# First attention block of a two-layer kernel rebuilt: queries and keys projected directly in turned form, scores computed twice, maxima added as contraction rows, softmax sums by matmuls with ones

### Which function is being tuned?

```python
# layer 0: x (64,128,160), context (64,120,96), 20 heads of 8
h1 = ln(x, n1_g, n1_b)
x = attn(h1, h1, q1, k1, v1, o1_w, o1_b, 20) + x        # self
h2 = ln(x, n2_g, n2_b)
x = attn(h2, context, q2, k2, v2, o2_w, o2_b, 20) + x   # cross
h3 = ln(x, n3_g, n3_b)
a, g = split(h3 @ ff_w1 + ff_b1, 2)
x = (a * gelu(g)) @ ff_w2 + ff_b2 + x

def attn(x, ctx, wq, wk, wv, wo, bo, heads):
    q, k, v = x @ wq, ctx @ wk, ctx @ wv                # split into heads
    a = softmax(einsum('bhid,bhjd->bhij', q, k) * dh ** -0.5)
    return einsum('bhij,bhjd->bhid', a, v) @ wo + bo
# layer 1: cross attentions with 8 heads of 20, an output projection, a residual
```

### What does the change do?

Both attentions of the block work on "pairs" of head groups, five pairs for two items (40 pairs in all; the fifth holds heads 16 to 19 of both items). For one pair:

- q and k are projected with the head channels on the partitions, so that no stack is turned; the operands are plain float32 instead of split fp32r halves.
- First scores: two matmuls of 512 columns (64 rows of the array each, at rows 0 and 64) against keys spread over four blocks by GpSimd; VectorE takes the maxima of 1024 columns at once.
- Two matmuls of 128 columns (`join_max`) set the negated maxima into spare contraction rows of the queries; VectorE spreads the result over four blocks.
- Second scores, turned (keys on the partitions): again two matmuls of 512 columns on 64 rows each. ScalarE does one exponential of 1024 columns, without bias or sum, straight into the operand of the weighted sum. The exponentials are no longer turned.
- The weighted sum takes 32 float32 matmuls of 128 columns for the first 16 heads of one item: 16 with values, 16 with ones, which give the sums. The fifth pair takes 16 for two items. VectorE takes reciprocals of the sums and multiplies.

Buffers, weights layouts and loads, and the points where the feed-forward layer's first tiles are put in follow from that; the feed-forward's `f`, `gate` and `hT_low` get buffers of their own. The core of the diff:

```diff
+ATTENTION_PIECES = [("wq", 512), ("wk", 512), ("wv", D), ("wo", D), ("wo_tail0", D), ("wo_tail1", D)]
+SELF_TAIL_PIECES = [("wq", 512), ("wk", 512), ("wv", D)]
+CROSS_TAIL_PIECES = [("wq", 512)]
+MARK_PIECES = [("mask", 4), ("ones_rows", 1), ("ones", 128)]
...
+        M.self_w.load(sp, d)
+        sp.wait_ge(tails_zeroed, 2)
+        M.self_t.load(sp, d)
+        M.marks.load(sp, d)
         load_x(sp, 1)
...
-    wqs = (sb("wqs_self", [128, 3 * D], F32R), sb("wqs_cross", [128, D], F32R))
-    norm = Norm(nc, ctx, M, "a")
-    hT, hsT = sb("hT", [128, N]), sb("hsT", [128, N], F32R)
-    qs, ks = sb("qs", [N, H * 32], F32R), sb("ks", [N, H * 32], F32R)
-    qT, kT = sb("qT", [128, 2, GROUPS, N], F32R), sb("kT", [128, 2, GROUPS, N], F32R)
-    kB = sb("kB", [128, 2, 4, N], F32R)
-    negmax = sb("negmax", [128, H])
-    p, pT = sb("p", [N, 2, 5, 512]), sb("pT", [128, 5, 512])
-    sums = sb("sums", [N, 2, H])
-    rec, rec_wide = sb("rec", [N, H]), sb("rec_wide", [N, 256])
-    recT, aT = sb("recT", [128, 256]), sb("aT", [128, 256])
-    v, vpad = sb("v", [128, 2, D]), sb("vpad", [128, 2, H, 32])
...
+    qT, kT = sb("qT", [128, SLOTS, N]), sb("kT", [128, SLOTS, N])
+    kB, qB = sb("kB", [128, 2, 4, N]), sb("qB", [128, 2, 4, N])
+    negmax = sb("negmax", [N, 2, 2, 64])
+    pT, vpad = sb("pT", [128, 4, 1024]), sb("vpad", [128, 4, H, 32])
+    rec = sb("rec", [128, N])
+    aT, aT_tail = sb("aT", [128, 4, N]), sb("aT_tail", [128, 2, N])
...
+    def pair_items(n):
+        d, s = divmod(n, SLOTS)
+        return (2 * d, 2 * d + 1) if s == TAIL else (2 * d + s // 2,)
...
+        def place_blocks(n):
+            pool.wait_ge(qk_ready, n + 1)
+            if n >= 2:
+                pool.wait_ge(s1_done, n - 1)
+            nk = pair_keys(n)
+            pool.tensor_tensor(kB[:, n % 2, :, 0:nk], kT[:, n % SLOTS, 0:nk].unsqueeze(1).broadcast_to([128, 4, nk]),
+                               mask.unsqueeze(2).broadcast_to([128, 4, nk]), ALU.mult).then_inc(kB_ready, 1)
...
+        def copy_qk(n):
+            act.wait_ge(qk_done, n + 1)
+            if n >= SLOTS:
+                act.wait_ge(s2_done, n - SLOTS + 1)
+            nk = pair_keys(n)
+            act.activation(qT[:, n % SLOTS, :], QK[:, 0:N], ACT.Copy)
+            act.activation(kT[:, n % SLOTS, 0:nk], QK[:, N:N + nk], ACT.Identity, bias=ones_rows).then_inc(qk_ready, 1)
...
+        def exps(n):
+            act.wait_ge(s2_done, n + 1)
+            if n >= 4:
+                d, s = divmod(n - 4, SLOTS)
+                act.wait_ge(pv_done, 3 * d + s // 2 + 1)
+            nk = pair_keys(n)
+            act.activation(pT[0:nk, n % 4, :], S2[0:nk, :], ACT.Exp, scale=scale).then_inc(p_ready, 1)
...
+        def order(i, d, phase):
+            at(exps, i, PAIRS)
+            at(copy_qk, i + 4, PAIRS)
+            if phase == 0:
+                at(copy_hT, 2 * d + 2, J)
+            elif phase == 1:
+                at(copy_v, 2 * d + 1, J)
+            elif phase == 2:
+                at(copy_hT, 2 * d + 3, J)
+            elif phase == 4:
+                at(copy_v, 2 * d + 2, J)
...
+        def reduce_max(n):
+            dve.wait_ge(s1_done, n + 1)
+            if n >= 2:
+                dve.wait_ge(t_done, n - 1)
+            nk = pair_keys(n)
+            src = S1[:, :].rearrange("p (a m n) -> p a m n", a=2, m=4)[:, :, :, 0:nk]
+            dve.tensor_reduce(negmax[:, n % 2, :, 32:36], src, AX.X, ALU.max, negate=True).then_inc(max_ready, 1)
+        def place_queries(n):
+            dve.wait_ge(t_done, n + 1)
+            if n >= 2:
+                dve.wait_ge(s2_done, n - 1)
+            dve.tensor_tensor(qB[:, n % 2, :, :], QM[:, 0:N].unsqueeze(1).broadcast_to([128, 4, N]),
+                              mask.unsqueeze(2).broadcast_to([128, 4, N]), ALU.mult).then_inc(qB_ready, 1)
...
+        def divide(w):
+            d, part = divmod(w, 3)
+            dve.wait_ge(pv_done, w + 1)
+            if part < 2:
+                j, rows, sums = 2 * d + part, 128, PV[:, N:2 * N]
+                if j >= 4:
+                    dve.wait_ge(o_done, j - 3)
+                to = aT[:, j % 4, :]
+            else:
+                rows, sums = 64, PV[64:128, 0:N]
+                if d >= 2:
+                    dve.wait_ge(o_done, 2 * d - 2)
+                to = aT_tail[0:64, d % 2, :]
+            dve.reciprocal(rec[0:rows, :], sums).then_inc(rec_ready, 1)
+            dve.wait_ge(rec_ready, w + 1)
+            dve.tensor_tensor(to, PV[0:rows, 0:N], rec[0:rows, :], ALU.mult).then_inc(a_ready, 1)
...
-        def exps(j, c):
-
-            u = j % 2
-            act.wait_ge(s_reduced, 5 * j + c + 1)
-            if j >= 2:
-                act.wait_ge(p_turned, 5 * (j - 2) + c + 1)
-                if c == 0:
-                    act.wait_ge(rec_ready, j - 1)
-            nk = keys(j)
-            for k, n in enumerate(heads(c)):
-                last = act.activation(p[:, u, c, 128 * k:128 * k + nk], score_bank(j, c)[:, 128 * k:128 * k + nk], ACT.Exp,
-                                      bias=negmax[:, 4 * c + k:4 * c + k + 1], accum_out=sums[:, u, n:n + 1])
-            last.then_inc(p_ready, 1)
...
+        def project_qk(n):
+            s, items = n % SLOTS, pair_items(n)
+            cross = items[0] // B
+            W, T = weights[cross], tails[cross]
+            if n in (0, PAIRS // 2):
+                pe.wait_ge(W.loaded, 16)
+                pe.wait_ge(T.loaded, 16)
             if cross:
                 pe.wait_ge(M.ctx_loaded, 16)
-                last = pe.matmul(QKV[0:NC_, D:3 * D], M.ctxT[:, j % B, :], W.piece("wkv", C), start=True, stop=True)
-            last.then_inc(qkv_done, 1)
-
-        def turn_stack(j, part):
-            pe.wait_ge(low_ready, 2 * (j + 1))
-            if j >= 1:
-                pe.wait_ge(turned_copied, 3 * j + PART_ORDER.index(part))
-                if part == 0 and j + 1 < J:
-
-                    pe.wait_ge(hT_ready, 2 * (j + 2))
-            blocks = [[(qs, g, g) for g in range(4)], [(ks, g, g) for g in range(4)], [(qs, 4, 0), (ks, 4, 1)]][part]
-            for src, g, at in blocks:
-                rows = N if src is qs else keys(j)
-                last = pe.transpose(turn_bank(j, part)[:, 128 * at:128 * at + rows], src[0:rows, 128 * g:128 * g + 128].bitcast(F32),
-                                    M.ident[0:rows, 0:rows])
-            last.then_inc(turned, 1)
-
-        def scores(j, c):
-            u = j % 2
-            if 5 * j + c >= 3:
-                pe.wait_ge(p_ready, 5 * j + c - 2)
-            if c == 0:
-                pe.wait_ge(turned_copied, 3 * (j + 1))
-            bank, nk = score_bank(j, c), keys(j)
-            if c == 4:
-                pe.wait_ge(blocks_ready, j + 1)
-                last = pe.matmul(bank[:, :], qT[:, u, 4, :], kB[:, u].rearrange("p k n -> p (k n)"), start=True, stop=True)
+            pe.wait_ge(hT_ready, items[-1] + 1)
+            if n >= 1:
+                pe.wait_ge(qk_ready, n)
+            kinds = (2, 3) if s == TAIL else (s % 2,)
+            ends = (0, len(items) - 1)
+            for which, out in (("wq", QK[:, 0:N]), ("wk", QK[:, N:N + pair_keys(n)])):
+                for e, (j, kind) in enumerate(zip(items, kinds)):
+                    cols = slice(128 * kind, 128 * kind + 128)
+                    if cross and which == "wk":
+                        last = pe.matmul(out, W.piece("wk", C)[:, cols], M.ctxT[:, j % B, :], start=(e == ends[0]),
+                                         stop=(e == ends[1]))
+                        continue
+                    pe.matmul(out, W.piece(which)[:, cols], hT[:, j % 4, 0, :], start=(e == ends[0]), stop=False)
+                    last = pe.matmul(out, T.piece(which)[:, cols], hT[:, j % 4, 1, :], start=False, stop=(e == ends[1]))
+            last.then_inc(qk_done, 1)
...
+        def scores1(n):
+            pe.wait_ge(kB_ready, n + 1)
+            if n >= 1:
+                pe.wait_ge(max_ready, n)
+            nk = pair_keys(n)
+            for a in range(2):
+                rows = slice(64 * a, 64 * a + 64)
+                last = pe.matmul(S1[:, 512 * a:512 * a + 512].rearrange("p (m n) -> p m n", m=4)[:, :, 0:nk],
+                                 qT[rows, n % SLOTS, :], kB[rows, n % 2, :, 0:nk], start=True, stop=True,
+                                 tile_position=(64 * a, 0))
+            last.then_inc(s1_done, 1)
+        def join_max(n):
+            pe.wait_ge(max_ready, n + 1)
+            if n >= 1:
+                pe.wait_ge(qB_ready, n)
+            pe.matmul(QM[:, 0:N], M.ident[:, :], qT[:, n % SLOTS, :], start=True, stop=False)
+            pe.matmul(QM[:, 0:N], negmax[:, n % 2, :, :].rearrange("p a c -> p (a c)"), M.ident[:, :], start=False,
+                      stop=True).then_inc(t_done, 1)
...
+        def scores2(n):
+            pe.wait_ge(qB_ready, n + 1)
+            if n >= 1:
+                pe.wait_ge(p_ready, n)
+            nk = pair_keys(n)
+            for a in range(2):
```

(148 more changed lines are left out.)

516 lines of the change are left out of this document (188 added, 328 removed).

### What does the profiler show before the change?

How to read it: one execution, slowest core, us unless ns; L and a number is a source line. 1 busy time by engine, 2 the same in 40 slices (tenths; PEclk the granted TensorE clock), 3 DMA queues, 4 the chain that set the end, 5 groups by cost and what they waited for, 6 DMA issues and landing times.

```text
span 346.2 us, 8225 instructions; the slowest of 8 cores (338.3 to 346.2 us)
## 1 busy us (share of the span) xinstructions
PE 321.9 (93%) x2624; PEld 240.2 (69%) x2624; DVE 228.6 (66%) x611; ACT 240.0 (69%) x1099; POOL 136.1 (39%) x307
## 2 busy tenths in 40 slices
PE   0389999999999999999999969999999999999995
PEld 0156766777677777777777647878877777877674
DVE  1755657988889888888888644422366666666673
ACT  1018748998899988899988934321687777777771
POOL 6651212744556566555634477113211330222000
PEclk9999999999999999999999989999999999999997
DMA  6970000000000000000000000000000000000000
GB/s 149 291 265 1 3 1 2 3 6 2 2 2 2 3 1 3 1 2 2 4 0 2 3 1 0 2 0 2 1 1 2 11 12 0 12 11 1 9 11 22
DMA packets 3370, 7.34 MB, mean 21 GB/s; under 512 B 416, under 2 KB 2592, under 8 KB 3072
## 3 DMA queue, kind: packets, MB, share of 16 engines
q1 hardware_dynamic: 3328, 6.81, 6.8%
HBM read 6.16 MB, written 0.66 MB: 20 GB/s over the span
## 4 chain that ended last, share of the span: by engine, by line
PE 91%; DVE 3%; DMA 2%; ACT 2%; issue 1%; SPq 0%; DVEq 0%; ACTq 0%
PE bank L637 14%; PE bank L624 11%; PE bank L657 8%; PE bank L607 7%; PE bank L1352 5%; PE bank L1349 5%; PE bank L1365 4%; PE bank L590 3%; PE bank L938 3%; PE bank L1402 3%; DMA X<-in_x 2%; PE bank L620 2%; PE bank L1324 2%; PE bank L923 2%; PE bank L1435 2%; PE bank L1422 1%
## 5 line engine op out<-in xcount | busy, mean ns | idle before, releaser
L416 ACT ACTIVATE p_a<-bank,negmax_a 128x128 f32<-128x128 f32 (+1 forms) x320 | 112.2, 393 | 10.1 <-DVE negmax_a L489 10.0
L416 ACT ACTIVATION_READ_ACCUMULATOR p_a<-bank,negmax_a 128x1 f32 x320 | 75.6, 236 | 0.0
L489 DVE TENSOR_REDUCE negmax_a<-bank 128x4 f32<-128x512 f32 (+1 forms) x80 | 53.2, 666 | 6.2 <-PE bank L624 3.4
L637 PE MATMUL bank<-ident,p_a 128*128 128x128 f32 (+1 forms) x320 | 54.3, 295 | 0.3 <-ACT pT_a L425 0.3
L1137 ACT ACTIVATE p_l<-bank,negmax_l 128x116 f32<-128x116 f32 (+1 forms) x128 | 44.5, 354 | 7.7 <-DVE negmax_l L1203 6.6
L1203 DVE TENSOR_REDUCE negmax_l<-bank 96x2 f32<-96x256 f32 (+1 forms) x64 | 26.3, 410 | 28.4 <-PE bank L1349 15.4
L624 PE MATMUL bank<-kT_a,qT_a 32*128 32x128 f32 (+1 forms) x256 | 44.5, 300 | 0.0
L624 PEld LDWEIGHTS bank<-kT_a,qT_a 32*128 32x128 f32 x256 | 35.4, 201 | 12.4 <-issue 12.2
L637 PEld LDWEIGHTS bank<-ident,p_a 128*128 128x128 f32 (+1 forms) x320 | 35.0, 144 | 12.9 <-issue 10.1
L657 PE MATMUL bank<-pT_a,vpad_a 128*32 128x128 f32 (+1 forms) x640 | 34.8, 291 | 0.0
L425 ACT ACTIVATE pT_a<-bank 128x512 f32<-128x512 f32 (+1 forms) x48 | 30.2, 630 | 6.1 <-PE bank L637 6.1
(11 more groups left out here) (179 smaller groups left out, 717.7 us busy)
## 6 DMA issues: line engine op xcount, KB each, us to landing
ff_pack_sb<-in_ff_pack SPq DMA_DIRECT2D x1, 1685.0 KB, 15.1
last_pack_sb<-in_last_pack SPq DMA_DIRECT2D x1, 1360.0 KB, 18.2
self_pack_sb<-in_self_pack SPq DMA_DIRECT2D x1, 640.0 KB, 9.4
VEC<-in_vectors SPq DMA_DIRECT2D x1, 640.0 KB, 11.9
out<-yt_l SPq DMA_DIRECT2D x8, 80.0 KB, 1.6
X<-in_x SPq DMA_DIRECT2D x1, 480.0 KB, 8.2
cross_pack_sb<-in_cross_pack SPq DMA_DIRECT2D x1, 480.0 KB, 10.9
ctxT<-in_ctxT SPq DMA_DIRECT2D x1, 360.0 KB, 10.3
```

Of the source, the lines that this page charges most:

```text
L416: last = act.activation(p[:, u, c, 128 * k:128 * k + nk], score_bank(j, c)[:, 128 * k:128 * k + nk], ACT.Exp, bias=negmax[:, 4 * c + k:4 * ...
L489: dve.tensor_reduce(negmax[:, 4 * c:4 * c + 4], src, AX.X, ALU.max, negate=True).then_inc(s_reduced, 1)
L637: last = pe.transpose(PT[(u + c) % 2][0:nk, 128 * k:128 * k + N], p[:, u, c, 128 * k:128 * k + nk], M.ident[:, :])
```

### What were the times without the change?

| | |
|---|---|
| median of 3 runs | 343.43 us (341.71 to 347.41) |
| profiled execution | span 346.2 us, core 2 (the other cores 338.3 to 340.2) |
| TensorE busy | 321.9 us (93%), 2624 matmuls |
| VectorE, ScalarE, GpSimd busy | 228.6, 240.0, 136.1 us |
| chain that ended last | TensorE 91% of the span |
| granted TensorE clock of core 2 | 0.989 |

### What did the forecast say?

The prediction took TensorE to bound the block: 13.5 instead of 10.6 us an item over 16 items gives 46 us more, about 4 come back, so some 42 more: 385 us, range 350 to 418.

### Faster or slower?

The kernel now needs 8.7% more time.

The rebuilt kernel takes 374.13 us (median; 373.66 to 375.04), the kernel before 345.42 us beside it: a ratio of 1.087, 95% interval 1.078 to 1.096. It is slower by about 29 us. The profiled executions have spans of 372.3 and 346.2 us, 26.1 us apart.

A forecast was written before the change was run, and what follows sets the result against it.

The forecast's parts named there:

- Which engine bounds: Steady attention block: TensorE is the bound, busy 40.00 of 40 us, with ScalarE at 35.80 and VectorE at 33.83.
- Old price of an item: TensorE in the old attention block: 379 instructions in 40 us, 100 per cross stage, make about 10.6 us an item.
- Scores: New score matmuls for two items: 17.6 us if row halves run in series, 8.8 if fully overlapped; 12.5 taken.
- Weighted sums: Matmuls with values and with ones, two items: 80 at 0.09 us each, 7.2 us of TensorE.
- Joining the maxima: Matmuls that put the maxima into the queries: 2.2 us of TensorE for two items.
- The projections of queries and keys: Query and key projections in the rebuilt attention block: 4.6 us of TensorE for two items.
- The 0.44 us: Price read from old distances between starts: one 512-column fp32r instruction takes 0.44 us, about 0.86 ns a column.
- The end of the block: Where attention meets the feed-forward: about 4 us come back as the feed-forward's first tiles fill waits.
- The sum: Whole kernel: (13.5 - 10.6) x 16 = 46 us more, about 4 back, some 42 more: 385 us.
- The 1 us an item taken off beforehand: New attention work on TensorE: 14.5 us an item at most, 13.5 taken because long tile runs may overlap better.
- The way to the other side: Full overlap, two items in 22 us of TensorE, old ScalarE waits gone: about 334 us; faster by over 2%: 0.10.

### Why was the prediction right?

**Main cause.** The change adds work to the engine that was full. TensorE was busy for 40.00 of 40 us in the steady part of the attention block before and after, and the block, from the first scores to the end of the last weighted sum, took 171.6 to 172.2 us before (10.7 an item) and 197.5 to 198.7 after (12.4 an item): 26 us more. On the one slowest core of the profile before it took 178.3 us, because that core ran at about half speed up to 48 us; against it the loss is 20.3 us, 18.9 of them TensorE's busy time. That the block goes by TensorE's own instructions is shown, not only read: with the first scores' matmuls in fp32r (one instruction each instead of two) the kernel took 351.6 us instead of 374.1, so that of 24.8 us of TensorE time removed 22.5 came back, and without first scores and maxima it took 321.7 us. Another 7.4 us were lost between the last weighted sum and the feed-forward layer, where the change put the last two outputs behind a shared bank; with the outputs in a free bank and the feed-forward's fourth item taken earlier, and nothing else, the kernel took 367.6 us. Both edits together gave 345.8 us, a ratio of 1.004 (0.994 to 1.014) to the kernel before: the two add up, and together they are as large as the loss.

**Which engine bounds.** The prediction took TensorE as the bound and ScalarE, busy for 35.80 of 40 us, as second. Right. ScalarE fell to 14.92 of 40 us, and nothing was gained by it; there was little to gain, since TensorE stood idle for only 1.1 of the 178.3 us of the block before (2.6 of 171.7 on core 1). With the one exponential of 1024 columns cut into eight, 0.44 us longer per pair (17.6 us over all pairs), the kernel took 375.8 us instead of 374.1.

**Old price of an item.** Forecast 10.6 us, by the count of instructions in 40 us. Right: from item to item TensorE's timeline repeats after 10.75 us in the self attention and 10.57 in the cross attention (by the starts of L644). The 11.1 us that the whole block of the slowest core gives (178.3 / 16) hold its slow start.

**Scores.** Forecast at 12.5 us for two items, since the second instruction of a float32 matmul was to hold back the first of the next. This step was wrong. The four 512-column instructions of a pair take 0.95 to 0.97 us, so two items take about 9.6 us. That is full overlap of the row halves: with the same instructions ordered so that halves on different rows were never neighbours, one half alone took the same 0.95 to 0.97 us and the kernel 462.8 us, 88.7 more, about 81 of them by the order and the rest mostly by a lower clock. The Trainium skill, page "TensorEngine Tiling (Array Packing)", section "Key Properties", says that different tiles can load weights and multiply in parallel; this trace agrees, with two 64-row tiles at full overlap.

**Weighted sums.** Forecast at 0.09 us for a matmul on a 32-column tile, from batches of eight instructions in the old trace (0.35 us for four matmuls). In batches of 32 instructions the new trace shows 0.90 us for sixteen, 0.056 each, and 0.99 for the sixteen behind them, where a change of tile shape follows; so the 80 matmuls of two items cost about 4.8 us and not 7.2. The old figure held the change from one tile shape to another in every short batch, as a place near the end of the old block shows:

```profile
199.87 0.65 PE L657 MATMUL bank<-pT_a,vpad_a 120*32 120x128 f32 x16
200.44 0.33 PE L644 MATMUL bank<-ident,rec_wide_a 128*128 128x128 f32 x1
```

Two batches in a row take 0.57 us and not twice 0.35: the second four matmuls cost 0.22 us, 0.055 each, and 0.13 us go with the change of shape. The prediction had foreseen that long runs might overlap better and taken 1 us an item off; the traces give more.

**Other terms.** Joining the maxima: 0.54 us a pair, 2.7 for two items against 2.2 forecast; the second of the two matmuls, ahead of the 64-row tiles, takes 0.32 us from start to start and the first 0.22. The projections of queries and keys straight into turned form, in float32: in the self attention 4 x 1.0 + 1.9 = 5.9 us for two items, in the cross attention 4.5, so 5.2 in the mean against 4.6. These were too low. Altogether the forecast was 13.5 us an item; the trace repeats after 25.55 us for two items in the self attention and 23.38 in the cross attention, 12.2 us an item.

**A figure misread.** The 0.44 us that the prediction took for a 512-column fp32r instruction is not its price: in a run of such matmuls in the feed-forward layer they start 0.23 us apart. The old row stood between two batches of 32-column tiles and most likely held the changes of shape. The figure fitted by luck, since each of the two instructions of a float32 matmul does take about 0.48 us. Taken rightly, it would have said at once what the change gives up: an fp32r matmul of 512 columns costs 0.23 us, a float32 one close to four times that.

**The end of the block.** Forecast: 4 us come back where the feed-forward's first tiles fill waits. Wrong in sign: 4.7 us became 12.0. The output projection of the last two items waited 3.72 us for the feed-forward to free their bank, and the feed-forward's first matmul then 4.01 us, behind the last renormalisation in VectorE's order. With the outputs in a free bank and the feed-forward's fourth item taken ahead on VectorE, the stretch was 6.0 us.

**The sum.** Forecast 385 us, 42 more than before; measured 374.1, some 29 more. For the block itself 46 us were forecast, and 26 are measured on all cores but the slowest one before. The terms came to 28.9 us for two items where the trace shows 24.5: scores 3.0 and weighted sums 2.4 too high, joins 0.5 and projections 0.6 too low. The 1 us an item taken off beforehand had covered about half of it; what was left, 13.5 instead of 12.2, makes 20 us too much over 16 items. The end of the block took 11 us the other way. Two smaller things had no term: the first scores come earlier in the rebuilt kernel (1.7 us on the slowest cores, 5 on most), and the slowest core before lost 6 us in its slow start, which the rebuilt kernel did not. So the direction and the bound were understood; that 385 us lies within 11 of the measured time is partly luck, as 20 us too much in the block stood against 11 too little at its end.

**The way to the other side.** The prediction named full overlap of row halves and column tiles, two items in 22 us of TensorE, and old hidden waits that vanish. The overlap came: the row halves overlapped fully, and the column tiles took 0.056 us a matmul. But two items still took 24.5 us, with the joins, the projections and the changes of tile shape in them, and there were hardly any old waits to lose.

### What carries over to other kernels?

Before an engine that is not the full one is relieved, add up what the redesign asks of the full one, in instructions times the distance between their starts: here each copy, transpose and exponential saved was paid for with float32 matmuls on TensorE, which had no room. Take such a distance from a long run of the same shape, and a change of tile shape as a price of its own. If a value only shifts a softmax, as a maximum does, it needs no full precision: fp32r alone for it was worth 22.5 us. Before a price is read from the slowest core, look whether the other cores show it too: here one core's slow start hid 6 of 26 us. When work is batched in twos, look at the last batch: what it waits for, and what is queued behind it, is a term of its own.

### What did the runs show of the hardware?

- Two score matmuls on rows 0 to 63 and 64 to 127, into different banks, overlapped fully even though each is two instructions: 0.97 us for both, 0.96 for one alone.
- Two fp32r score matmuls of 512 columns on the two halves took 0.34 us from start to start, against 0.96 in float32. In series, 512-column fp32r instructions of the feed-forward layer start 0.23 us apart, and at the low clock at the block's end 0.43 (207.23 to 207.66 us before; 232.39 to 232.81 after).
- After score matmuls on half the rows, the matmul behind the first full-array matmul starts 0.33 us later where 0.22 is usual (107.64 to 107.97 with the halves apart; 112.81 to 113.03 in the rebuilt kernel). The Trainium skill, page "TensorEngine Tiling (Array Packing)", section "Key Properties", says that changing the tiling mode, not just the tile, drains TensorE; the 0.11 us more agree with that.
- Eight exponentials of 128 columns, 305 ns each by their durations, took 1.47 us together; one of 1024 columns took 1.03.
- In the waits at the end of the block the granted clock fell: it was 0.80 in the mean between 220 and 222 us in the rebuilt kernel and 0.50, the level of 1.2 GHz, from 222 to 234, and matmuls there start twice as far apart. TensorE had been busy for 0.28 of the 4 us from 220 to 224.
- One of the eight cores of the kernel before ran at that pace up to about 48 us, the others up to 32 to 34 us; its span was 346.2 us and theirs 338.3 to 340.2.
